# A decoder block on one core: latent products issued earlier, the second query half in a ring bank, and the latent output product over 99 rows

## The edit

There are four edits, all in the first half.

- The latent output product: the value rows are stored three times side by side (96 columns, then three columns of ones), so that r12 gives the latent output three times over. ACT copies these 99 rows to `oT_sb`, now of type f32r; on the last group and the first row of ones a new DVE step r12 overwrites the copy by the remainder (f32 minus the rounded copy). The weights `wback` are laid out to match, once, by a new DVE step wb. The product r13 is then one f32r product over 99 rows.
- The second query half (r17b) goes into a ring bank instead of the latent bank, right behind the first half, without waiting for the first half's copy; the two copies to `Q2` stand next to each other on ACT.
- The steps r7, r8, r9, r11 and r12 move forward in the lists of their engines. On PE the order r16, pv1, r7, r17, kv, vt, rk, r8, r17b, r9 becomes r16, r7, pv1, r8, r17, r17b, r9, vt, kv, rk.
- The key remainder on DVE (kv) waits for the first ACT copy (kh) alone, and the value copies become a step kva of their own; a few routing steps (n3, g5, g6, and px, split off po) move.

```diff
-VW = 66
+VW = 3 * DC + 3
 AT = {
-    "PE": {"r4": -3.9, "r6": 0.5, "r7": 3.5, "kv": 5.8, "r8": 6.8, "r9": 7.9, "r11": 9.9, "r12": 11.9, "kT": 11.0, "r13": 15.3,
+    "PE": {"r4": -3.9, "r6": 0.5, "r7": 1.7, "kv": 5.8, "r8": 3, "r9": 5.05, "r11": 9, "r12": 10, "kT": 11.0, "r13": 14.9,
...
-    "ACT": {"mk": -7, "r7": 5.7, "kv": 6.3, "r8": 7.3, "r10": 8.2, "r11": 9.3, "r12": 12, "kT": 11.5, "r15": 18.9, "r16": 21.4,
-           "r17": 24.6, "r17b": 26.4, "c": 33.8, "s0": 34.9, "s1": 36.4, "s2": 37, "s3": 37.6, "s4": 38.1, "s5": 39.4, "pv1": 41.8,
+    "ACT": {"mk": -7, "r7": 3.95, "kv": 6.3, "kva": 6.9, "r8": 4.6, "r10": 5.95, "r11": 9.3, "r12": 10.3, "kT": 11.5, "r15": 18.9, "r16": 21.4,
+           "r17": 24.6, "r17b": 24.65, "c": 33.8, "s0": 34.9, "s1": 36.4, "s2": 37, "s3": 37.6, "s4": 38.1, "s5": 39.4, "pv1": 41.8,
...
-    "POOL": {"r1": -12, "r4": -2.2, "r7": 3.9, "r13": 17.4, "kL": 29.5, "r17": 46.3, "wo": 51.5, "xT": 60, "sc0": 74.6, "sc1": 77.4, "sc2": 80.5,
+    "POOL": {"r1": -12, "r4": -2.2, "r7": 2.3, "r13": 17.4, "kL": 29.5, "r17": 46.3, "wo": 51.5, "xT": 60, "sc0": 74.6, "sc1": 77.4, "sc2": 80.5,
...
-READ = {"kv": ("klo", 1), "kT": ("KA", 1), **{f"mx{u}": ("rmax", u + 1) for u in range(6)}, "c": ("Q3c", 2),
+READ = {"r17b": ("Q2", 2), "kv": ("va", 1), "kT": ("KA", 1), **{f"mx{u}": ("rmax", u + 1) for u in range(6)}, "c": ("Q3c", 2),
...
-        prob, probT, oT_sb = (two(n, [P, P]) for n in ("prob", "probT", "oT_sb"))
+        prob, probT = (two(n, [P, P]) for n in ("prob", "probT"))
+        oT_sb = two("oT_sb", [P, P], f32r)
...
             def r7(b):
                 act.wait_ge(S["rsn"], nth("rsn", b))
-                copy(v_sb[b % 2][:, 0:DC], R_PS[b % 2][:, 4 * DC:5 * DC]).then_inc(S["v_sb"], 1)
+                copy(v_sb[b % 2][:, 0:3 * DC].rearrange("p (t c) -> p t c", t=3), R_PS[b % 2][:, 4 * DC:5 * DC].unsqueeze(1).to_broadcast([P, 3, DC])).then_inc(S["v_sb"], 1)
...
             def r12(b):
                 act.wait_ge(S["oT"], nth("oT", b))
-                copy(oT_sb[b % 2][0:DC + 1, :], R_PS[b % 2][0:DC + 1, 0:P]).then_inc(S["oT_sb"], 1)
+                copy(oT_sb[b % 2][0:VW, :], R_PS[b % 2][0:VW, 0:P]).then_inc(S["oT_sb"], 1)
...
-                    copy(Q2[b % 2][0:CR, hf, :, :, :], R_PS[b % 2][0:CR, :].rearrange("p (h a n) -> p a h n", h=HG, a=2)).then_inc(S["Q2"], 1)
+                    o = ring_bank("r17b", b) if hf else R_PS[b % 2]
+                    copy(Q2[b % 2][0:CR, hf, :, :, :], o[0:CR, :].rearrange("p (h a n) -> p a h n", h=HG, a=2)).then_inc(S["Q2"], 1)
...
+            def r12(b):
+                low = slice(2 * DC, 3 * DC + 1)
+                dve.wait_ge(S["oT_sb"], nth("oT_sb", b))
+                v.tensor_tensor(oT_sb[b % 2][low, :], R_PS[b % 2][low, 0:P], oT_sb[b % 2][low, :].bitcast(f32), ALU.subtract).then_inc(S["ol"], 1)
...
             def kv(b):
-                dve.wait_ge(S["va"], nth("va", b))
+                dve.wait_ge(S["kh"], nth("kh", b))
...
             def r13(b):
                 if b == 0:
-                    pe.wait_ge(S["folded"], 2)
-                pe.wait_ge(S["oT_sb"], nth("oT_sb", b))
-                t.matmul(R_PS[b % 2][:, 0:D], oT_sb[b % 2][:, :], wback[:, :], start=True, stop=True).then_inc(S["o1"], 1)
+                    pe.wait_ge(S["wlo"], 2)
+                pe.wait_ge(S["ol"], nth("ol", b))
+                t.matmul(R_PS[b % 2][:, 0:D], oT_sb[b % 2][0:VW, :], wback[0:VW, :], start=True, stop=True).then_inc(S["o1"], 1)
...
-                    else:
-                        pe.wait_ge(S["Q2"], nth("Q2", b, 1))
+                    o = ring("r17b", b) if hf else R_PS[b % 2]
                     for h in range(HG):
-                        last = t.matmul(R_PS[b % 2][0:CR, h * P:(h + 1) * P], qN[b % 2][:, 2 * h + hf, :, :].rearrange("p a c -> p (a c)"), identr[:, :], start=True, stop=True)
+                        last = t.matmul(o[0:CR, h * P:(h + 1) * P], qN[b % 2][:, 2 * h + hf, :, :].rearrange("p a c -> p (a c)"), identr[:, :], start=True, stop=True)
                     last.then_inc(S["qT"], 1)
```

More of the change, by code:

```diff
@@ L54 @@
 AT = {
[2 rows of a table removed]
[2 rows of a table added]
            "c": 32.9, "sm": 34.4, "s0": 34.5, "s1": 35.6, "s2": 36.1, "s3": 36.6, "s4": 36.8, "s5": 37.6, "pv0": 38.9, "pv1": 40.2,
-           "vt": 43.5, "oT": 46.6, "wo": 50.8, "xT": 56.9, "lg": 58.0, "rk": 62.9, "la1": 74.5 + (SEEN - 1) * PERIOD,
+           "vt": 42.6, "oT": 46.6, "wo": 50.8, "xT": 56.9, "lg": 58.0, "rk": 62.9, "la1": 74.5 + (SEEN - 1) * PERIOD,
            "la2": 80 + (SEEN - 1) * PERIOD, "la3": 87.8 + (SEEN - 1) * PERIOD},
[2 rows of a table removed]
[2 rows of a table added]
            "oT": 46.9, "xT": 57.8, "g1": 60.1},
[1 row of a table removed]
[1 row of a table added]
            "wqc": 17, "r16": 22.2, "mx0": 27.9, "mx1": 28.6, "mx2": 29.3, "mx3": 30.2, "mx4": 31, "mx5": 31.5,
[1 row of a table removed]
-           "po": 62.9, "g7": 64, "g8": 73.7, "g9": 74.2, "g10": 75.2, "g11": 75.4, "g12": 75.6, "g13": 75.8, "la1": 77.4 + (SEEN - 1) * PERIOD,
[1 row of a table added]
+           "po": 62.9, "px": 72.6, "g7": 73, "g8": 73.7, "g9": 74.2, "g10": 75.2, "g11": 75.4, "g12": 75.6, "g13": 75.8, "la1": 77.4 + (SEEN - 1) * PERIOD,
            "la2": 83 + (SEEN - 1) * PERIOD, "la3": 88.2 + (SEEN - 1) * PERIOD},
-    "POOL": {"r1": -12, "r4": -2.2, "r7": 3.9, "r13": 17.4, "kL": 29.5, "r17": 46.3, "wo": 51.5, "xT": 60, "sc0": 74.6, "sc1": 77.4, "sc2": 80.5,
+    "POOL": {"r1": -12, "r4": -2.2, "r7": 2.3, "r13": 17.4, "kL": 29.5, "r17": 46.3, "wo": 51.5, "xT": 60, "sc0": 74.6, "sc1": 77.4, "sc2": 80.5,
            "sc3": 82.6, "sc4": 84.5, "sc5": 86.4, "sc6": 87.7},
-    "SP": {"ldx": -6.0, "ldc": -2.0, "n3": 42.5, **{f"w{n}": 25.0 + 12.0 * n for n in range(10)}}}
-ONCE = {"mi", "mk", "wqs", "wqc", "la1", "la2", "la3"} | {f"w{n}" for n in range(10)}
+    "SP": {"ldx": -6.0, "ldc": -2.0, "n3": 54, **{f"w{n}": 25.0 + 12.0 * n for n in range(10)}}}
+ONCE = {"mi", "wb", "mk", "wqs", "wqc", "la1", "la2", "la3"} | {f"w{n}" for n in range(10)}
 PAIR0, PAIR = 47.1, 3.2
-SOON = {"g7": (0, -1.2, 0), **{f"g{n}": (-6, -10.6, -12.5) for n in range(8, 14)}, **{f"sc{k}": (-5, -9.26 + 1.1 * k - (0, 2.8, 5.9, 8, 9.9, 11.8, 13.1)[k], -11 + 1.1 * k - (0, 2.8, 5.9, 8, 9.9, 11.8, 13.1)[k]) for k in range(SENT)}}
+SOON = {"n3": (0, 2.1, 0), "g5": (-10.6, -10.6, 0), "g6": (-10.35, -10.35, 0), "px": (-9.65, -9.65, 0), "g7": (-9, -10.2, 0), **{f"g{n}": (-6, -10.6, -12.5) for n in range(8, 14)}, **{f"sc{k}": (-5, -9.26 + 1.1 * k - (0, 2.8, 5.9, 8, 9.9, 11.8, 13.1)[k], -11 + 1.1 * k - (0, 2.8, 5.9, 8, 9.9, 11.8, 13.1)[k]) for k in range(SENT)}}
 END = {
@@ L76 @@
     "ACT": {"oT": 47.3, "xT": 53.6, "g1": 57},
-    "DVE": {"wo": 50.6, "n3": 52.2, "g1": 56.9, "g2": 57.9, "g3": 58, "g4": 58.1, "g5": 58.2, "po": 60.3, "g6": 61, "g7": 61.1},
+    "DVE": {"wo": 50.6, "n3": 52.2, "g1": 56.9, "g2": 57.9, "g3": 58, "g4": 58.1, "g5": 58.2, "po": 60.3, "px": 60.35, "g6": 61, "g7": 61.1},
     "POOL": {"r17": 28.5, "wo": 48.4}}
@@ L152, in decoder_kernel @@
         half, eps = one(), one()
-        wc, wback, wqkv_sb = sb("wc", [P, KC, DC]), sb("wback", [P, D]), sb("wqkv_sb", [P, 5 * DC])
+        wc, wback, wqkv_sb = sb("wc", [P, KC, DC]), sb("wback", [P, D], f32r), sb("wqkv_sb", [P, 5 * DC])
+        bout_sb = sb("bout_sb", [P, D])[3 * DC:VW, :]
         gb_sb, bo_sb = sb("gb_sb", [DC, 2]), sb("bo_sb", [P, D])
@@ L247, in decoder_kernel @@
         PER = dict(Q2=2, Q3c=2, qT=2, mx=6, rmax=6, s=6, e=6, pv=2, cu=4, gu=2, keep=2, mr1=2, e8=2, fsum=4)
-        names = ("wsum w_tok w_first w_kv w_small w_more wgu wd setup_v setup_g setup_p folded zw "
+        names = ("wsum wlo ol w_tok w_first w_kv w_small w_more wgu wd setup_v setup_g setup_p folded zw "
                  "cen mv1 xeps c mvc rsc chat chatT chT qkv rc rsn qk v_sb qkT qkT_sb "
                  "ss smax p rden pT pT_sb oT oT_sb o1 x1 mv2 rs2 x1b x1nT x1nT_sb q qh ql qT Q2 "
[1 row of a table removed]
[1 row of a table added]
                  "mx rmax cT Q3c s e pv vc vt rdx on oT2 oT2_sb wo x2 ve mv3 rs3 x2n "
@@ L298, in ldx @@
                     sp.wait_ge(S["zw"], 2)
-                    small("w_small", (wqkv_sb[0:DC, :], wqkv), (wback[DC:DC + 1, :], bout))
+                    small("w_small", (wqkv_sb[0:DC, :], wqkv), (bout_sb, bout.to_broadcast([3, D])))
             def ldc(b):
@@ L380, in _ @@
             gp.memset(wqkv_sb[:, :], 0.0).then_inc(S["zw"], 1)
-            gp.memset(wback[:, :], 0.0).then_inc(S["zw"], 1)
+            gp.memset(wback[:, :].bitcast(f32), 0.0).then_inc(S["zw"], 1)
             gp.memset(half[:, :], -0.5).then_inc(S["setup_g"], 1)
@@ L385, in _ @@
                 gp.memset(chT[p][:, :], 0.0).then_inc(S["setup_g"], 1)
-                gp.memset(v_sb[p][:, DC:], 1.0).then_inc(S["setup_g"], 1)
+                gp.memset(v_sb[p][:, 3 * DC:], 1.0).then_inc(S["setup_g"], 1)
             for p in range(2):
                 gp.memset(qkT[p][:, :, :], 0.0).then_inc(S["setup_g"], 1)
```

(33 more changed lines are left out.)

## What the kernel has to compute

```python
def _L0_attn_ref(x, W_to_kv, W_compress, ln_gamma, ln_beta, W_q_comp, W_kv_comp, W_comp2lat, W_out_res, b_out_res):
    kv_latent = x @ W_to_kv.T
    c = kv_latent @ W_compress.T                 # 32 features
    ch = (c - mu) * jax.lax.rsqrt(var + LN_EPS) * ln_gamma + ln_beta
    q = ch @ W_q_comp.T
    kv = ch @ W_kv_comp.T
    k, v = jnp.split(kv, 2, axis=-1)
    q = q * cos + _rotate_half(q) * sin
    k = k * cos + _rotate_half(k) * sin
    scores = jnp.where(causal[None], jnp.einsum('btd,bsd->bts', q, k) * scale, -1e30)
    attn = jax.nn.softmax(scores, axis=-1)
    o = jnp.einsum('bts,bsd->btd', attn, v)
    z = o @ W_comp2lat.T
    return z @ W_to_kv + z @ W_out_res.T + b_out_res

x = x + _L0_attn_ref(_layernorm(x), ...)
x = x + _L0_xattn_ref(_layernorm(x), ctx, ctx, mask, w_q, w_k, w_v, w_o, b_o)   # 32 heads, 8 groups
x = x + _L0_ffn_ref(_layernorm(x), gate_weight, gate_up_proj, down_proj)         # top 8 of 32 experts
```

## Baseline

| what | value |
|---|---|
| time, median of 3 (range) | 575.6 us (574.08 to 577.62) |
| profiled execution: its own time, its span | 575.73 us, 573.9 us |
| PE busy in the span | 485.6 us (85%) |
| DVE, ACT, POOL busy | 379.1, 313.5, 327.8 us |
| chain that ended last | PE 59%, DVE 15%, issue 8%, ACT 7% |

### Its profile

One profiled execution on the slowest core, in us unless ns is written; L12 is line 12 of the kernel. 1 busy time (PEld: TensorE's weight loads), 2 busy tenths in 40 slices (PEclk: granted clock), 3 DMA queues, 4 the chain that ended last, 5 costly groups with the idle time before them and its releaser, 6 DMA issues.

```text
span 573.9 us, 12310 instructions
## 1 busy us (share of the span) xinstructions
PE 485.6 (85%) x3120; PEld 410.6 (72%) x3120; DVE 379.1 (66%) x1854; ACT 313.5 (55%) x869; POOL 327.8 (57%) x473
## 2 busy tenths in 40 slices
PE   4689999999999999997697679897989889879840
PEld 2567777777777777775496569896979779769730
DVE  4356887887778788877474525444455447878696
ACT  3477777777778777763443325444544544535430
POOL 4121377767766777776546654555565556565570
PEclk9999999999999999998887959898989898979975
DMA  6422448622222323221643658775544569897575
GB/s 202 145 86 67 157 136 241 192 93 95 94 94 93 105 94 94 78 77 74 183 141 122 222 175 266 234 236 172 171 125 123 167 175 310 289 308 239 199 246 215
DMA packets 52261, 93.79 MB, mean 163 GB/s; under 512 B 9974, under 2 KB 41246, under 8 KB 52002
## 3 DMA queue, kind: packets, MB, share of 16 engines
q1 hardware_dynamic: 37346, 46.11, 27.9%
q0 software_dynamic: 12240, 32.14, 15.0%
q10 hardware_dynamic: 2608, 14.76, 7.6%
HBM read 53.61 MB, written 43.41 MB: 169 GB/s over the span
## 4 chain that ended last, share of the span: by engine, by line
PE 59%; DVE 15%; issue 8%; ACT 7%; DMA 3%; another core or an unknown queue 3%; POOL 3%; SPq 1%; POOLq 0%; DVEq 0%; ACTq 0%
PE bank L1411 16%; PE bank L1443 9%; PE bank L1104 5%; DVE NM L789 4%; PE bank L1362 4%; PE bank L1245 3%; PE bank L1287 3%; DVE NM L791 2%; PE bank L1261 2%; PE bank L1433 2%; PE bank L1292 2%; PE bank L1140 2%; PE bank L1226 1%; PE bank L1166 1%
## 5 line engine op out<-in xcount | busy, mean ns | idle before, releaser
L469 POOL DMA_INDIRECT rows<-rowb,idx x112 | 111.1, 992 | 63.9 <-DVE rowb L889 35.0
L1411 PE MATMUL bank<-wgu_sb,PT 128*128 x572 | 116.5, 350 | 19.0 <-ACT PT L496 14.0
L1411 PEld LDWEIGHTS bank<-wgu_sb,PT 128*128 128x128 f32 x572 | 99.7, 204 | 22.2 <-issue 21.9
L479 POOL DMA_INDIRECT parts<-PT,dst_all x72 | 71.8, 997 | 51.3 <-ACT PT L496 26.1
L496 ACT ACTIVATE PT<-bank 128x512 f32<-128x512 f32 x108 | 61.7, 600 | 58.2 <-remote 30.3
L1443 PE MATMUL bank<-wd_sb,VC 96*128 x286 | 82.1, 413 | 6.5 <-issue 6.5
L998 DVE SCALAR_TENSOR_TENSOR PT<-PT,bank 128x192 f32<-128x192 f32 x72 | 25.2, 350 | 83.2 <-ACT PT L623 68.5
L1443 PEld LDWEIGHTS bank<-wd_sb,VC 96*128 96x128 f32 x286 | 57.6, 209 | 13.0 <-issue 7.7
L623 ACT ACTIVATE PT<-bank 128x192 f32<-128x192 f32 x72 | 23.8, 331 | 62.9 <-PE bank L1411 51.4
L589 ACT ACTIVATE PT<-bank 128x512 f32<-128x512 f32 x96 | 53.5, 618 | 4.7 <-PE bank L1261 4.6
L496 ACT ACTIVATE VC<-bank 96x256 f32<-96x256 f32 (+1 forms) x88 | 37.3, 424 | 26.1 <-PE bank L1292 13.1
(11 more groups left out here) (270 smaller groups left out, 1145.8 us busy)
## 6 DMA issues: line engine op xcount, KB each, us to landing
pool_a<-rows SPq DMA_DIRECT2D x96, 148.5 KB
qN<-rows SPq DMA_DIRECT2D x47, 148.5 KB
wgu_sb<-wgu_d SPq DMA_DIRECT2D x8, 768.0 KB
rows<-pad SPq DMA_DIRECT2D x33, 152.0 KB
pool_a<-parts ACTq DMA_DIRECT2D x5, 896.0 KB
KA<-parts ACTq DMA_DIRECT2D x5, 896.0 KB
Q<-parts ACTq DMA_DIRECT2D x5, 896.0 KB
wd_sb<-wd_d SPq DMA_DIRECT2D x2, 1536.0 KB
```

Of the source, the lines that this page charges most:

```text
L469: gp.indirect_dma_start(out=rows, out_offset=bass.IndirectOffsetOnAxis(ap=idx[b % 2][:, k:k + 1], axis=0), in_=rowb[b % 2][:, :], in_offse ...
L479: gp.indirect_dma_start(out=parts, out_offset=bass.IndirectOffsetOnAxis(ap=dst[q % NDST][:, j:j + 1], axis=0), in_=yb[q % FEED][:, j, :], ...
L1411: last = t.matmul(GU_PS[q % 2][:, j * 2 * NI:(j + 1) * 2 * NI], xTb[q % 2][:, j, k * P:(k + 1) * P], wgu_sb[:, k, one_of(expert[i]), :].sq ...
```

## A guess before measuring

The prediction took the middle of the first half as close to bound by TensorE's own work. From 575.6 us it took 6.2 (product) and 4 (idle regained), added 0.6 (weight set-up): 566 us, range 557 to 576.

## Measured

The kernel now needs 3.8% more time.

The changed kernel takes 598.65 us (median of 10; 594.59 to 607.95) against 575.44 us (573.30 to 578.57): a ratio of 1.038, with a 95% interval of 1.034 to 1.043. It is slower by some 23 us, where 566 us was forecast.

The account below looks back on a forecast made before the run.

Parts of the forecast that it names:

- 0.25 us a block of TensorE's idle time as regained: First half, TensorE: removed waits give back 0.25 us of some 0.85 us idle a block, 4 us in all.
- The waits that it named: TensorE's chain leaving for copies of first query half and latent queries and keys, 0.58 and 0.38 us, with gaps around.
- 0.39 us a block to the new output product: Latent output product, on the chain: 0.51 us becomes 0.12, saving 0.39 us a block, 6.2 us over 16 blocks.
- the price of one product: Latent output product: one f32r product of 256 columns is worth 0.12 us, as two stand with 0.24 us.
- this step hidden beside the row maxima: New remainder on VectorE, about 0.2 to 0.3 us, should mostly hide beside the row maxima, VectorE being 80% busy.
- the strongest way to a slower kernel: Early latent transposes wait 0.7 us for rotation, up to 1 us more for GpSimd's scatter: 592 us; slower given 0.09.

## Afterwards

### Why the prediction was wrong

**The main cause.** The kernel became slower by 23 us (ratio 1.038), mainly because TensorE now stands still for 1.6 to 2.1 us in nearly every block (19.6 us in 11 waits of the trace), ahead of the third row-maximum product. It waits there for a PSUM bank of the ring: the bank in which the key and value product of a coming block was computed a moment before. That bank is free only when ScalarE has copied the values out of it; the change makes this copy wait for VectorE's key remainder, and puts the remainder behind the first row maximum in VectorE's list. In the trace the maximum begins at 182.69 us, the remainder at 183.36, the copies at 183.61 and 183.74, and TensorE goes on at 184.17 after 2.11 us of idle. When that one entry of VectorE's list was moved back ahead of the row maxima, the ratio fell from 1.038 to 1.0125. When the key and value product was taken early on all three engines, the wait vanished from the trace, and the ratio was 1.013. So some two thirds of the loss hang on when this bank is filled and drained. How much of that is the wait itself is not shown: with the remainder moved, as much was given back as with the wait gone, though in the one trace taken, of an execution of 596.25 us, 1.4 us of the 1.8 us a block were still there.

**The step that failed.** The prediction counted 0.25 us a block of TensorE's idle time as regained, from the waits that the change removes. Measured in a block at full clock, the idle time rose from 0.7 to 2.4 us. The waits that it named are indeed gone: the latent score product, which waited up to 0.3 us for the copy of the latent queries and keys, is no longer among TensorE's waits. But it counted only what the edits free, and put down nothing for what the new order costs. The key and value product now stands behind the early latent steps, both query halves and the transposes of the attention heads, so TensorE begins it only just ahead of the row maxima (180.06 us, and the first of them 180.58), where in the kernel before it was issued some 3 us ahead of them. Since it changed places with the transposes of the attention heads, its bank falls to the third row-maximum product; the ring's new user, the second query half, plays no part in that. The diff showed all of it: the new order on TensorE, the release of the bank moved from the key remainder to the value copies, and the remainder moved from 7.6 to 9.3, while VectorE's first row maximum of the block before stands at 27.9 less a period of 18.74, which is 9.16.

**The product.** The prediction gave 0.39 us a block to the new output product, as work taken off TensorE and off the chain, and took the price of one product from two that stood in the chain with 0.24 us. The product itself did get shorter: it is recorded with 0.37 us where the pair before had 0.68. In a block at full clock TensorE's busy time fell by 0.15 us (15.02 to 14.88), and by 0.2 us with the product alone changed. The blocks did not become shorter by it. In the old order the same edit made the kernel slower by 1.1%: the new remainder on VectorE (0.29 us, and 0.29 us of idle ahead of it) stands ahead of the layer norm whose output TensorE transposes next, and TensorE waited there for 0.4 us in each block. The prediction had this step hidden beside the row maxima, because VectorE is busy 80% of the time. An average of 80% says nothing of one place: VectorE is not free where the step was put, and its next result was on the path. The changed kernel moves the layer norm's output forward, and this wait is not among TensorE's there. With the old product put back inside the new order, the ratio went from 1.038 to 1.054, which looks like the forecast's saving but is not: blocks at full clock were no longer for it (17.1 to 17.2 us, and 17.2 to 17.3 with the new product), with much the same wait at the bank, and eight blocks instead of five had a stretch of lower clock.

**The other side.** The prediction named the early latent transposes, which wait for GpSimd, as the strongest way to a slower kernel, at 592 us. That this came near the measured time is luck: TensorE's products stood still there only once from 60 to 260 us, for 0.4 us, and with the sum of the rotated queries and keys put ahead of the scatter in GpSimd's list the kernel stayed slow, at a ratio of 1.046.

**The clock.** Stretches of lower clock come on top. Blocks at full clock take 17.3 us (15.8 before), and blocks with such a stretch 18.2 to 18.5 us. With 1.5 us in a dozen blocks, 18 us, and about 1 us more in four or five of them, this comes to 22 or 23 us, and the first half lost 21.7. With the key and value product taken early, no wait that came in every block was over 0.6 us, and the clock stayed at 1.00 from 60 to 260 us.

**What stays open.** With the wait for the bank gone, 1.3% is left (0.5 us a block). TensorE then waits up to 0.6 us at each of two places: for VectorE's normalised attention rows, and at the first row-maximum product. Which edit brings these, the early latent steps or the longer list of VectorE between the row maxima and the next block, was not told apart. It is also open why moving the key remainder gave back as much as taking the whole wait away, and what decides in which blocks the clock falls.

### What to carry to other kernels

When the order of the users of a buffer pool used in turn changes, write down for every later user whose buffer it now takes, when that one is filled, and when it is drained: a place in the pool is not free because its own step is fast. In engines with fixed lists, a step that frees a shared buffer belongs ahead of the long steps that depend on the next use of that buffer. And a saving measured in busy time is to be placed at the spot where it falls: the same shorter product was paid for with a new wait in one order, and in the other the blocks at full clock were no shorter for it.

### What the runs showed of the hardware

Waits of 1.6 to 2.1 us in a stage in which TensorE is otherwise busy were followed, in some blocks only, by a stretch at a lower granted clock (0.66 over 4 us in one place), in which a product of 1.03 us took 1.91. It was not the longest waits that were followed by one: in three of the four cases between 60 and 260 us the wait just ahead had been of 1.6 us. The kernel before, with waits of at most 0.4 us in that stage, kept 1.00 throughout, as did the changed kernel with the key and value product taken early, whose waits were up to 0.6 us in every block and in three places up to 1.0. This was not foreseen, and it makes a wait cost more than its own length: blocks with such a stretch were about 1 us longer.
